# Two shared-expert groups moved behind the routed jobs, beside attention's first rows and the final combine

## The edit

Of the 8 shared groups, 6 now run before the jobs (SH = 6) and 2 behind them (LATE = 2). The weights of the shared expert are loaded and split once more for these two. The next stage's first steps are given to the expert layer as an object `end`: its DMA queue, ScalarE, GpSimd and VectorE call it at the marked places, so that attention's weights are loaded during the jobs and split before the last one, and attention's first rows, or the combine's, are read and added while TensorE is on the late groups. The combine has no block of its own any more, 6 buffers in place of 4, and its stores are issued by the same queue as its loads. In the planning, the fourth set of names comes ahead of the low parts of its group, all four are found before the last early group, the gates are worked out earlier, and one shared group (the sixth) lies between the list of tokens and the first job. In attention, the second batch's expert rows are added later, and the state's product is made head by head in place of two heads at a time.

```diff
+LATE = 2
...
                 job(Job(0, n), False)
+            sp.wait_ge(hid_done, KH * SH)
+            end.weights(sp)
             all_jobs(sp, job, first=CYCLE, last=JOBS - 1)
+            sp.wait_ge(w.w1_split, JOBS + 1)
+            sp.dma_start(w.w1_in[:, :, :], dram["sw1"].rearrange("(k p) h -> p k h", p=P)).then_inc(w.w1_loaded, 16)
             e = expert_of(JOBS - 1)
             load_w2(JOBS - 1, e)
             load_b2(Job(0, JOBS - 1), e, True)
+            sp.wait_ge(w.w2_split, JOBS + 1)
+            sp.dma_start(w.w2_in[:, :, :], dram["sw2"].rearrange("(k p) d -> p k d", p=P)).then_inc(w.w2_loaded, 16)
+            end.sync(sp)
...
+            act.wait_ge(exp_in, 1)
+            act.activation(probs[:, :, :], probs[:, :, :], ACT.Exp).then_inc(exp_out, 1)
             hidden(shared_bias, 0, 0, False)
             high(0, False)
-            act.wait_ge(exp_in, 1)
-            act.activation(probs[:, :, :], probs[:, :, :], ACT.Exp).then_inc(exp_out, 1)
-            for g in range(1, G - 1):
+            for g in range(1, SH):
                 hidden(shared_bias, g, g, True)
                 high(g, True)
-            hidden(shared_bias, G - 1, G - 1, True)
-            w1_high(1, G)
-            high(G - 1, True)
-            job_high(Job(0, 0), G)
+            w1_high(1, SH)
+            job_high(Job(0, 0), SH)
+            act.wait_ge(tables_ready, 1)
             all_jobs(act, job, last=JOBS - 1)
+            end.scalar(act)
             job(Job(0, JOBS - 1), False)
+            for n in range(LATE):
+                i = SH + JOBS + n
+                hidden(shared_bias, i, i, True)
+                high(i, True)
+                if n == 0:
+                    w2_high(JOBS + 1, i)
         @block.vector
         def _(dve):
...
-            for n in range(CHUNKS):
+            for n in range(CHUNKS - 1):
...
+            for n in range(CHUNKS - 1):
                 name_slots(n)
-                if n == CHUNKS - 1:
-                    dve.wait_ge(exp_out, 1)
-                    link(dve.tensor_reduce(total[:, :], probs[:, :, :], AX_X, ALU.add))
-                    link(dve.reciprocal(total[:, :], total[:, :]))
-                    link(dve.tensor_tensor(probs[:, :, :], probs[:, :, :], total[:, :].unsqueeze(2).to_broadcast([P, TILES, E]),
-                                           ALU.mult))
-                    dve.wait_ge(chosen_done, 1)
-                    link(dve.scalar_tensor_tensor(out=k.gate[:, :, :], in0=probs[:, :, :], scalar=0.5, in1=chosen[:, :, :],
-                                                  op0=ALU.mult, op1=ALU.mult))
-                    dve.tensor_tensor(picked[:, 0, :, :], k.gate[:, :, :], best[:, :, :], ALU.mult)
-                    link(dve.tensor_tensor(picked[:, 1, :, :], k.gate[:, :, :], next_best[:, :, :], ALU.mult))
-                    link(dve.tensor_reduce(k.pair_gate[:, :, :], picked[:, :, :, :], AX_X, ALU.add))
-                shared(n + 2)
+                low(n + 1)
+                add(n, n)
+            name_slots(CHUNKS - 1)
...
+            low(SH - 2)
+            add(SH - 3, SH - 3)
+            experts()
...
-            low(G + final.number, final.width)
+            final, late = Job(0, JOBS - 1), SH + JOBS
+            end.split(dve)
+            job(final, False)
+            w.w2_low(dve, JOBS)
             take(final.ahead(-1), True)
-            w.w2_low(dve, JOBS)
+            low(late)
             take(final, True)
+            w.w2_low(dve, JOBS + 1)
+            low(late + 1)
+            add(SH, late)
+            end.rows(dve)
+            add(SH + 1, late + 1)
+            end.rest(dve)
         @block.tensor
...
+            def late_first(n):
+                i = SH + JOBS + n
+                pe.wait_ge(w.w1_split, JOBS + 2)
+                first(group(SH + n), i, i, False)
+            def late_second(n):
+                pe.wait_ge(w.w2_split, JOBS + 2)
+                second(SH + JOBS + n, True)
...
-            for n in range(CHUNKS):
+            for n in range(CHUNKS - 1):
                 shared_first(n + 2)
                 second(n + 1, True)
                 find_slots(n)
-            shared_first(G - 2)
-            second(G - 3, True)
-            shared_first(G - 1)
-            second(G - 2, True)
+            find_slots(CHUNKS - 1)
+            shared_first(SH - 1)
+            second(SH - 2, True)
+            second(SH - 1, True)
             turn(Job(0, 0), False)
             job_first(Job(0, 0))
             turn(Job(0, 1), True)
-            second(G - 1, True)
             all_jobs(pe, job, first=1, last=JOBS - 1)
             job_first(Job(0, JOBS - 1))
             job_second(Job(0, JOBS - 2))
+            late_first(0)
             job_second(Job(0, JOBS - 1))
-def combine(nc, k, dram, name, stores):
-    R = 4
-    with ExitStack() as ctx:
-        got = ctx.enter_context(nc.sbuf_tensor(f"{name}_got", [P, R, GT, TOP, D], F32))
-        got_in = [nc.alloc_semaphore(f"{name}_got_in{r}") for r in range(R)]
...
+            for n in range(1, LATE):
+                late_first(n)
+                late_second(n - 1)
+            late_second(LATE - 1)
...
+class Combine:
+    R = 6
+    def __init__(self, nc, ctx, k, dram, name):
+        self.k = k
+        self.got = ctx.enter_context(nc.sbuf_tensor(f"{name}_got", [P, self.R, GT, TOP, D], F32))
+        self.got_in = [nc.alloc_semaphore(f"{name}_got_in{r}") for r in range(self.R)]
+        self.added, self.half_added = nc.alloc_semaphore(f"{name}_added"), nc.alloc_semaphore(f"{name}_half_added")
+        self.stored = nc.alloc_semaphore(f"{name}_stored")
+        self.y_rows = dram["slot_y"][0:TOP * T].rearrange("(g t p a) d -> g p t a d", t=GT, p=P, a=TOP)
+        self.out_rows = dram["out"].rearrange("b n d -> (b n) d").rearrange("(g t p) d -> g p t d", t=GT, p=P)
+    def sync(self, sp):
+        def load(g):
+            sp.dma_start(self.got[:, g % self.R, :, :, :], self.y_rows[g]).then_inc(self.got_in[g % self.R], 16)
+        sp.wait_ge(self.k.rows_stored, 16 * Job(0, JOBS).tiles_before)
+        for g in range(self.R):
+            load(g)
+        for g in range(G):
+            sp.wait_ge(self.added, GT * (g + 1))
+            sp.dma_start(self.out_rows[g], self.k.x[:, GT * g:GT * (g + 1), :]).then_inc(self.stored, 16)
+            if g + self.R < G:
+                load(g + self.R)
+        sp.wait_ge(self.stored, 16 * G)
+    def weights(self, sp):
+        pass
+    def scalar(self, act):
+        pass
+    def gpsimd(self, pool):
+        pass
+    def split(self, dve):
+        pass
+    def gated(self, dve, g):
+        k = self.k
+        dve.wait_ge(self.got_in[g % self.R], 16 * (g // self.R + 1))
+        if g >= SH:
+            dve.wait_ge(k.out_taken, GT * (JOBS + g + 1))
+        else:
+            dve.wait_ge(k.based, G)
+        for a, done in ((0, self.half_added), (1, self.added)):
+            for t in range(GT):
+                if a:
+                    dve.wait_ge(self.half_added, GT * g + t + 1)
+                xt = k.x[:, GT * g + t, :]
+                dve.scalar_tensor_tensor(out=xt, in0=self.got[:, g % self.R, t, a, :],
+                                         scalar=k.pair_gate[:, a, GT * g + t:GT * g + t + 1],
+                                         in1=xt, op0=ALU.mult, op1=ALU.add).then_inc(done, 1)
+    def rows(self, dve):
+        self.gated(dve, 0)
+    def rest(self, dve):
+        for g in range(1, G):
+            self.gated(dve, g)
...
+class AttentionStart:
...
+    def weights(self, sp):
+        dram = self.dram
+        for n, (name, width) in enumerate((("Wq", 256), ("Wk", 256), ("Wv", 512), ("Wg", 512))):
+            at = (0, 256, 512, 1024)[n]
+            sp.dma_start(self.w_in[:, :, at:at + width], self.dram[name].rearrange("(k p) n -> p k n", p=P)
+                         ).then_inc(self.w_in_in[n // 2], 16)
+        sp.dma_start(self.wo_in[:, :, :], dram["Wo"].rearrange("(h p) d -> p h d", p=P)).then_inc(self.loaded, 16)
+        sp.dma_start(self.gnorm[:, :], dram["gnorm_w"].rearrange("(p o) -> p o", o=1)).then_inc(self.loaded, 16)
+        sp.dma_start(self.wgk[:, :, :], dram["Wgk"].rearrange("(k p) h -> p k h", p=P)).then_inc(self.loaded, 16)
+        sp.dma_start(self.bgk[:, :], dram["bgk"].rearrange("(o h) -> o h", o=1).to_broadcast([P, NH])).then_inc(self.loaded, 16)
+    def sync(self, sp):
+        sp.wait_ge(self.k.rows_stored, 16 * Job(0, JOBS).tiles_before)
+        self.load_outputs(sp, 0, False)
+    def scalar(self, act):
+        for n, part in enumerate((slice(0, 512), slice(512, WALL))):
+            act.wait_ge(self.w_in_in[n], 32)
+            act.activation(self.w_hi[:, :, part], self.w_in[:, :, part], ACT.Copy).then_inc(self.w_hi_done, 1)
+    def gpsimd(self, pool):
+        self.rsqrt(pool, 0)
+    def split(self, dve):
+        dve.wait_ge(self.loaded, 64)
+        for h in range(NH):
```

(129 more changed lines are left out.)

295 lines of the change are left out of this document (113 added, 182 removed).

## The computation

```python
x = x + 0.5 * ffn(layernorm(x))
x = x + attn(layernorm(x))          # 4 heads, chunks of 64, a state carried from chunk to chunk
x = x + 0.5 * ffn(layernorm(x))

def ffn(flat):                       # D = 256, H = 512, E = 8 experts, TOP_K = 2
    probs = softmax(flat @ router_w + router_b)
    topk_probs, topk_idx = top_k(probs, 2)
    shared = gelu(flat @ sw1 + sb1) @ sw2 + sb2
    h1 = gelu(einsum('td,edh->teh', flat, rw1) + rb1)
    expert = einsum('teh,ehd->ted', h1, rw2) + rb2
    return shared + einsum('ted,te->td', expert, weights)   # weights: the two chosen probs, else 0
```

## Where the time went without the edit

| what | value |
|---|---|
| time, median of 3 | 1294.29 us (1292.67 to 1294.37) |
| the profiled execution's own time | 1294.23 us |
| its span | 1292.5 us |
| TensorE matmul busy | 1106.4 us (86%) |
| VectorE busy | 871.5 us (67%) |
| ScalarE busy | 695.1 us (54%) |
| GpSimd busy | 466.4 us (36%) |
| mean granted TensorE clock | 0.939 |

### Profiler output for the unedited kernel

How to read it: one execution, slowest core, us unless ns; L and a number is a source line. 1 busy time by engine, 2 the same in 40 slices (tenths; PEclk the granted TensorE clock), 3 DMA queues, 4 the chain that set the end, 5 groups by cost and what they waited for, 6 DMA issues and landing times. The chain is left out here.

```text
span 1292.5 us, 21947 instructions
## 1 busy us (share of the span) xinstructions
PE 1106.4 (86%) x7083; PEld 993.0 (77%) x7083; DVE 871.5 (67%) x1766; ACT 695.1 (54%) x1164; POOL 466.4 (36%) x497
## 2 busy tenths in 40 slices
PE   2789999999996189999999999868899999999930
PEld 2579899989996178888888888747798898999930
DVE  4677566666664577977887876665884666666617
ACT  4634466666662155465556556365445666666600
POOL 3200436777763311211111110131014477777520
PEclk9899999999998599999999999869999999999965
DMA  7100336666662300100000000040004466666529
GB/s 233 66 1 1 111 127 196 193 197 199 194 193 69 131 33 33 34 0 32 32 0 32 0 2 1 1 146 18 1 14 130 158 194 195 199 200 198 159 69 353
DMA packets 88137, 133.92 MB, mean 104 GB/s; under 512 B 9060, under 2 KB 57096, under 8 KB 88072
## 3 DMA queue, kind: packets, MB, share of 16 engines
q1 hardware_dynamic: 68256, 87.84, 20.9%
q0 software_dynamic: 14976, 40.91, 10.3%
q10 hardware_dynamic: 4840, 4.36, 1.0%
HBM read 100.05 MB, written 33.03 MB: 103 GB/s over the span
## 5 line engine op out<-in xcount | busy, mean ns | idle before, releaser
L875 PE MATMUL ffn_out_ps<-ffn_w_hi,ffn_h_hi 128*128 128x256 f32 x880 | 255.5, 290 | 7.7 <-DVE ffn_w_lo L263 7.7
L407 POOL DMA_INDIRECT ffn_rows_in<-xn_rows,slot_tokens x156 | 179.9, 1153 | 225.6 <-issue 125.0
L875 PE MATMUL ffn_out_ps<-ffn_w_lo,ffn_h_hi 128*128 128x256 f32 x880 | 251.2, 285 | 0.0
L875 PE MATMUL ffn_out_ps<-ffn_w_hi,ffn_h_lo 128*128 128x256 f32 x880 | 251.1, 285 | 0.0
L415 POOL DMA_INDIRECT slot_y<-ffn_rows_out,slot_outs x156 | 172.9, 1108 | 149.5 <-DVE ffn_rows_out L624 111.8
L593 DVE TENSOR_TENSOR ffn_h_lo<-ffn_h,ffn_h_hi 128x512 fp32r<-128x512 f32 (+1 forms) x248 | 147.9, 628 | 94.6 <-ACT ffn_h_hi L516 94.4
L516 ACT ACTIVATE ffn_h_hi<-ffn_h 128x512 fp32r<-128x512 f32 (+1 forms) x248 | 138.9, 585 | 119.0 <-PE ffn_out_ps L875 118.9
L875 PEld LDWEIGHTS ffn_out_ps<-ffn_w_hi,ffn_h_hi 128*128 128x128 f32 x880 | 171.1, 194 | 8.9 <-DVE ffn_w_lo L263 8.1
L875 PEld LDWEIGHTS ffn_out_ps<-ffn_w_lo,ffn_h_hi 128*128 128x128 f32 x880 | 171.3, 195 | 0.5
L875 PEld LDWEIGHTS ffn_out_ps<-ffn_w_hi,ffn_h_lo 128*128 128x128 f32 x880 | 171.0, 194 | 0.0
L507 ACT ACTIVATE ffn_h<-ffn_hid_ps,job_b 128x512 f32<-128x512 f32 (+1 forms) x184 | 112.1, 622 | 86.8 <-PE ffn_hid_ps L862 72.8
(11 more groups left out here) (299 smaller groups left out, 2572.4 us busy)
## 6 DMA issues: line engine op xcount, KB each, us to landing
ffn_w_in<-in_rw SPq DMA_DIRECT2D x92, 512.0 KB, 3.9
xn_rows<-ffn_early SPq DMA_DIRECT2D x16, 512.0 KB, 3.0
attn_expert_out<-slot_y SPq DMA_DIRECT2D x8, 1024.0 KB, 5.5
ffn_combine_got<-slot_y SPq DMA_DIRECT2D x8, 1024.0 KB, 9.6
ffn_b_in<-in_rb SPq DMA_DIRECT2D x46, 128.0 KB, 4.1
x<-in_x SPq DMA_DIRECT2D x4, 1024.0 KB, 7.0
out_x<-x ACTq DMA_DIRECT2D x8, 512.0 KB, 9.3
ffn_rows_in<-xn_rows,slot_tokens POOLq DMA_INDIRECT x156, 3.5
```

The source lines that it names most:

```text
L407: pool.indirect_dma_start(rows_in[j.at][:, t, :], None, dram["xn_rows"], bass.IndirectOffsetOnAxis(ap=k.slot_tokens[:, j.cols + t:j.cols + ...
L875: last = pe.matmul(out_ps[:, t // 2, (t % 2) * D:(t % 2 + 1) * D], h[:, c, t * P:(t + 1) * P], w2[:, c, :], start=(c == 0 and n == 0 and t ...
```

## A guess before measuring

TensorE was taken to bound both expert layers and idle at their ends. First layer 28.5, second 27.4, attention's start 4, less 4 for weights: 56 us gained, so 1238 us; range 1226 to 1252, faster 0.95.

## Timing with the edit

Faster: a run takes 2.6% less time than it did.

| | median | ratio to before, 95% interval |
|---|---|---|
| before | 1294.26 us (1292.67 to 1294.37, 4 runs) | |
| after | 1260.41 us (1258.59 to 1262.31, 4 runs) | 0.9744 (0.9728 to 0.9759) |

The account below looks back on a forecast made before the run.

Parts of the forecast that it names:

- TensorE was the limit there: Both expert layers: TensorE limits while groups and jobs run and idles at their end; one shared group costs 11.4 us.
- its work would fit into the gaps: Ends of both expert layers: late halves fill idle TensorE time, 17 us of the 31.4 before attention in the first.
- two fewer groups bring the jobs 22.8 us forward: Ahead of the jobs, each layer: two fewer shared groups there start the jobs 22.8 us earlier.
- what else changes ahead of the jobs is about nothing in sum: Ahead of the jobs, both layers: the names' wait goes, a wait for the next weights opens; about nothing in sum.
- the names' wait of 3.6 us: Ahead of the jobs, both layers: the wait of 3.61 us for the first names should go.
- one wait for the next weights of 4 to 5 us: Behind the first job's first half, where nothing now lies: a wait of 4 to 5 us opens.
- Loading and splitting attention's weights in the jobs: During the jobs: splitting attention's weights there, and reloading the shared ones, costs about 4 us.
- The ends of the layers: From the jobs to attention and to the end: another 5.7 and 4.6 us, within layer gains of 28.5 and 27.4.
- The estimates of 26 us to attention and 46 us at the end: After the last job: attention begins some 26 us later; second layer's end takes about 9 until reads, then about 37.
- Attention was forecast to gain about 4 us at its start: Attention's start: weights already split and the second batch's additions later, about 4 us gained.
- The last job's second half was to be freed of its wait of 3.84 us and of half clock: Last job: a late first half, 5.5 us, before its second half covers the 3.84 wait and half-clock matmuls (about 2).

## Looking back

### Why the gain was real and why two fifths of it were missing

**The main cause.** The kernel became faster because two groups of the shared expert, 11.4 us of TensorE each and in both layers, left the stretch where TensorE is the limit and went where it stood idle: 31.4 us ahead of attention and some 50 us of reading and adding at the end. With the two groups put back before the jobs, and everything else of the change kept, the kernel took 1293.76 us, as the one before (1294.01 in the same rounds); with them behind the jobs it takes 1260.41. The merged stages and the new order of the planning brought nothing in sum by themselves. Whether the move would pay without the merged stages was not measured. That TensorE was the limit there, that its work would fit into the gaps and that the time would fall were forecast rightly.

The forecast gain was 56 us, and the profiled pair shows 35.2. Of the difference 13.3 us lie ahead of the jobs, about 3.4 at the first layer's end (7.4, of which 4 had been forecast as the cost of attention's weights) and 3.9 at the second's.

**The step that failed: two fewer groups bring the jobs 22.8 us forward, and what else changes ahead of the jobs is about nothing in sum.** The second jobs start only 16.3 and 16.0 us earlier. The sum set the names' wait of 3.6 us, which did go, against one wait for the next weights of 4 to 5 us ahead of the second job, which did open and measured 3.4. It had no term for the rest. In the first layer 2.9 us came ahead of the sixth group's second half, which now follows another second half directly, about 1.5 us of lower clock behind that wait (the half takes 7.3 us, 130.48 to 137.80, where it takes 5.8 elsewhere), and 1.5 us ahead of the last quarter of the third group's first half. In the second layer the first two were 3.1 and 1.5 us and the last 0.3; but there 4.2 us had been lost earlier, ahead of the names, mostly in waits of 1.4, 0.8 and 1.8 us where one of 2.5 had stood, and in the first group's second half, which took 7.3 us instead of 5.8.

Two limits lay one behind the other. The first is the order of the halves on TensorE. With VectorE's tables of biases put behind what the sixth group's second half waits for, its wait fell only from 2.9 to 2.2 us and the kernel took 1260.22 us. With that second half moved behind the first job's first half it took 1255.66 us, 4.8 less: both waits were gone, but TensorE now waited 7.2 us for the first job. That is the second limit. The first job's weights are asked for only when VectorE has made the list of experts, and that list stood behind the token list and a shared group's work. In the changed kernel this had not bound yet: those weights were split by 132.1, and the first job's rows were turned from 137.8 on. With the experts' tables made ahead of the token list as well, in time that VectorE spent idle, the gain on the changed kernel was 19.4 us in all (1241.05). The second jobs then came 24.6 us earlier than before the change in the first layer, more than the 22.8 forecast; in the second layer, counted from its start, 22.7. So the missing 6.5 and 6.8 us were the order of work on TensorE and VectorE, and no property of the move. The tables were not made alone in the early place, so how much they give without the sixth group's place stays open.

**Loading and splitting attention's weights in the jobs was forecast to cost about 4 us.** The size was right, though no row had been given for it, and what cost the time was not an engine's splitting but the queue. The first weights of job 4 (the fifth) stood behind eight loads of attention and were asked for about 6.6 us late. With attention's weights asked for behind job 0 instead, the kernel took 1255.68 us, 4.7 less, and on top of the other two placements 6.0 us less (1235.08). The queue works its list in order: the load of the third job's weights is issued at 151.58, right after VectorE had freed the buffer (151.41), and job 4's load at 177.22, after the last of the eight, and not when its buffer came free at 170.6. The Trainium skill, "DMA: Bandwidth & Descriptors", section "Anatomy of one DMA", says that a wait on a semaphore is done by the issuing sequencer ahead of the dispatch, and not by the DMA engines; these two issues agree with it.

**The ends of the layers were forecast to gain another 5.7 and 4.6 us.** From the second job to attention it became 1.7 us more, and from the second job to the end 0.7 us less. In the first layer about 5 us are the weights' queue. Most of the rest is that the late groups also cost something: from the last job to attention the kernel takes 28.6 us with them and 25.8 without, and from the last job's second half to the end of the span 48.6 us with them (1208.7 to 1257.3) and 44.6 without. The estimates of 26 us to attention and 46 us at the end held for a VectorE that has nothing beside them. In fact the low parts of a late group come ahead of the last job's rows, and the reads of `slot_y` are issued 10.1 us after the last job's second half in both layers, where without late groups it is 7.4 and 7.6 us.

**Attention was forecast to gain about 4 us at its start.** It gained 3.9, and 3.0 of them at its start: the first turn of a key tile came 20.4 us after attention's first matmul before and 17.5 us after it now. In the kernel before (start, us, operation):

```profile
465.27 0.51 PE L1599 MATMUL attn_k_ps<-ident,attn_kT 128*128 128x128 f32 x2
```

In the kernel after:

```profile
447.69 0.38 PE L1690 MATMUL attn_k_ps<-ident,attn_kT 128*128 128x128 f32 x2
```

The other 1 us came over the rest of its length, for reasons that no run separates.

**The last job's second half was to be freed of its wait of 3.84 us and of half clock.** So it was: TensorE goes from the late first half straight into it, and takes 5.75 us for it instead of 8.7 (404.82 to 413.5, in the first layer). Before, the granted clock was 0.50, the lower of the two levels, 1.2 GHz, in the 6 us behind that wait. The Trainium skill, "TensorE: Matmul & The Clock Gate", Part 1, gives 1.2 GHz for an array that has been idle and 2.4 GHz for a busy one; the trace agrees: in the second layer matmuls of 256 columns started 0.21 us apart behind the wait and 0.12 us apart from 1240.6 on.

### What to carry to other kernels

Work moved from a full stretch of an engine into its idle end is gained one for one only as long as it covered nothing. Moved work can cover two things. One is the hand-over between two dependent pieces that now stand side by side; here it cost 2.2 us and more each time. The other is a chain on another engine; follow it from its first input to the request for the next loads, and see what ends last without the cover. Here it was a list and a table of 6 us that could have been made at any time before. A load issued early for a later stage should stand where its queue has nothing urgent behind it.

### What the runs showed of the hardware that was not expected

The state's product was cut from two matmuls with weights of 128 columns into four with 64, at the same number of streamed columns. The timeline shows, before the change, two matmuls as four passes:

```profile
614.54 1.03 PE L1549 MATMUL attn_s_ps<-attn_v,attn_k_dec 128*128 128x256 f32 x4
```

and after it four matmuls as eight:

```profile
606.30 0.66 PE L1640 MATMUL attn_s_ps<-attn_v,attn_k_dec 128*64 128x128 f32 x8
```

Eight passes of 128 columns take 0.66 us, four of 256 took 1.03. The eight start in pairs, 0.11 us from pair to pair, where the four started 0.22 us apart: two passes that write to different halves of the partitions ran at the same time. The Trainium skill, "TensorEngine Tiling (Array Packing)", section "Theoretical Speedup", has up to twofold for a small dimension of at most 64; here it is 1.6 for the group with its end. There are 24 such places, three in each of 8 batches, but behind its start attention gained only about 1 us over its whole length, so most of the 0.37 us freed at each place did not show in the time.

The clock behind a wait is not settled by the wait's length: behind 3.36 us the same half of a job was granted 1.00, 0.78 and 0.65 in three places of two runs, and took 5.6, 7.1 and 8.3 us. A wait of 3.4 us can so cost 6. Behind waits of 2.20 us a shared second half was granted 0.77 in one run and took 7.3 us, and 1.00 in another and took 5.8.
